# Delta rule inverse: four doubling steps on 32x32 diagonal blocks in row and column squares of the array, then two joining steps

## What was changed

Steps 1 to 4 work on the four 32x32 diagonal blocks of each matrix, stored below one another in 128 partitions and 32 columns; each block's product goes to its own rows and columns of the array, one matmul instruction per block. Extra matmuls compute the diagonal blocks of the Gram matrix into their own columns of its bank. Step 5 joins pairs of 32x32 blocks into 64x64 halves, step 6 joins the two halves, both written into a full matrix `inverse` that was zeroed once. The operands of ScalarE and VectorE become correspondingly narrower. Step 4 is followed by copies of the blocks into `inverse` and `upper`. Six level numbers of the other work are raised by one. The setup makes narrow copies of the masks.

```diff
@@ -2338,6 +2338,14 @@
 SENT_PER_TURN = 4
 
 
+BL = 32
+BLOCKS = P // BL
+HALF_P = P // 2
+SMALL_LEVELS = 4
+HALF_LEVEL = SMALL_LEVELS + 1
+JOINED = BLOCKS + 2 + 2
+
+
 def slot_turns():
 
     order, late = [[] for _ in range(TURNS1 + 1)], []
@@ -2477,7 +2485,9 @@
             level_mask = d_sb("level_mask", [P, LEVELS, P])
             low = d_sb("low", [P, LEVELS - 1, P])
             d_first = d_sb("first", [P, 2, P])
-            unit2 = d_sb("unit2", [P, 2, P])
+            unit_c = d_sb("unit_c", [P, BL])
+            low_c = d_sb("low_c", [P, SMALL_LEVELS, BL])
+            first_c = d_sb("first_c", [P, 2, BL])
             d_stats, d_mean_var, d_rstd = ([two(f"{name}{i}_", shape) for i in range(2)] for name, shape in (
                 ("stats", [P, PT, 6]), ("mean_var", [P, PT, 2]), ("rstd", [P, PT])))
             d_offset = two("offset", [P, PT])
@@ -2487,10 +2497,14 @@
             eta_v = twice("eta_v", [P, PT, D])
             gT0 = twice("gT0", [P, LP])
             gT1 = twice("gT1", [P, P])
-            g_low = twice("g_low", [P, PT, LEVELS - 1, P])
-            g_first = two("g_first", [P, PT, 2, P])
-            inv = twice("inv", [P, PT, 2, P])
-            mid = d_sb("mid", [P, 2, PT, P])
+            g_low = twice("g_low", [P, PT, SMALL_LEVELS, BL])
+            g_half = twice("g_half", [P, PT, BL])
+            g_last = twice("g_last", [P, PT, HALF_P])
+            g_first = two("g_first", [P, PT, 2, BL])
+            inv = twice("inv", [P, PT, 2, BL])
+            inverse = two("inverse", [P, PT, P])
+            upper = two("upper", [HALF_P, PT, HALF_P])
+            mid = d_sb("mid", [P, 2, PT, HALF_P])
             rest = two("rest", [P, D])
             err = d_sb("err", [P, PT, 2, D])
             y = two("y", [P, PT, D])
@@ -2518,8 +2532,22 @@
         ps_n, ps_score = bank[6], bank[7]
         ps_xT, ps_13, ps_hT, ps_y, acc = bank[0], bank[1], bank[2], bank[3], bank[4:6]
 
-        def ps_mid(u):
-            return ps_mid_err[:, u * LP:(u + 1) * LP]
+        ps_mid = ps_mid_err[:, 0:4 * HALF_P].rearrange("p (u t c) -> p u t c", u=2, t=PT)
+
+        def ps_step(u):
+
+            return ps_inv[u][:, 0:4 * BL].rearrange("p (t i c) -> p t i c", t=PT, i=2)
+
+        def ps_last(u):
+            return ps_inv[u][0:HALF_P, 0:2 * HALF_P].rearrange("p (t c) -> p t c", t=PT)
+
+        def ps_blocks(u):
+            return ps_gram[u][:, LP + P:LP + P + PT * BL].rearrange("p (t c) -> p t c", t=PT)
+
+        def rows_of(i):
+            return slice(BL * i, BL * (i + 1))
+
+        FIRST_HALF, LAST_HALF = slice(0, HALF_P), slice(HALF_P, P)
 
         def ps_err(u, t):
             return ps_mid_err[:, u * LP + t * D:u * LP + (t + 1) * D]
@@ -2572,8 +2600,8 @@
                    (gain[:, :], delta["ln_gamma"].partition_broadcast(P)),
                    (shift[:, :], delta["ln_beta"].partition_broadcast(P))]
         ALL_D_WEIGHTS = 16 * len(d_loads)
-        D_CONSTS = 6
-        GRAM = 4
+        D_CONSTS = 10
+        GRAM = 6
         CONSTS = 6
         CASTS = 2
         WEIGHTS = 3
@@ -2582,8 +2610,8 @@
         SLOT = 9
 
 
-        OFFSET, TANH, TURN_K, GRAM_V, COPY_V = 1, 2, 2, 3, 4
-        START_INVERSE = (4, 5)
+        OFFSET, TANH, TURN_K, GRAM_V, COPY_V = 2, 2, 3, 4, 5
+        START_INVERSE = (5, 6)
         STATISTICS, NORMALISE, TURN_N, SCORES = 1, 2, 3, 4
         UP = (5, 6)
         SLOTS = 1
@@ -2661,6 +2689,9 @@
                 nc.gpsimd.memset(d_half_neg[:, :], -0.5).then_inc(d_const, 1)
                 nc.gpsimd.memset(d_eps[:, :], LN_EPS).then_inc(d_const, 1)
                 nc.gpsimd.memset(spike[:, P:], 0.0).then_inc(d_const, 1)
+                for u in range(2):
+                    nc.gpsimd.memset(inverse[u][:, :, :], 0.0).then_inc(d_const, 1)
+                    nc.gpsimd.memset(upper[u][:, :, :], 0.0).then_inc(d_const, 1)
                 nc.gpsimd.tensor_copy(spike[:, 0:P], keep.ident[:, :]).then_inc(d_const, 1)
                 nc.gpsimd.iota(d_own_i[:, :], pattern=[[0, P]], base=0, channel_multiplier=1).then_inc(d_const, 1)
                 nc.gpsimd.iota(d_other_i[:, :], pattern=[[1, P]], base=0, channel_multiplier=0)\
@@ -2783,6 +2814,11 @@
 
                             pe.wait_ge(gram_left[u], p)
                         part = [kT[:, u, t * P:(t + 1) * P] for t in range(PT)]
+                        for t in range(PT):
+                            for i in range(BLOCKS):
+                                own = part[t][:, rows_of(i)]
+                                nc.tensor.matmul(ps_blocks(u)[rows_of(i), t, :], own, own, start=True, stop=True,
+                                                 skip_group_check=True)
                         nc.tensor.matmul(ps_gram[u][:, 0:LP], part[0], kT[:, u, :], start=True, stop=True)
                         nc.tensor.matmul(ps_gram[u][:, LP:LP + P], part[1], part[1], start=True, stop=True)\
                             .then_inc(gram_done[u], 1)
@@ -2791,37 +2827,87 @@
                                                    stop=True)
                     ins.then_inc(v_done, 1)
 
+                def level_ready_for(u, p, l):
+                    if l == 1:
+                        pe.wait_ge(inv_started[u], p + 1)
+                        pe.wait_ge(gram_ready[u], GRAM * (p + 1))
+                        if p:
+
+                            pe.wait_ge(err_ready, PT * p)
+                            pe.wait_ge(y_sum_ready[u], p)
+                    else:
+                        pe.wait_ge(inv_ready[u], (LEVELS - 1) * p + l - 1)
+
                 def level(p, q, l):
-                    for u in range(2):
-                        if l == 1:
-                            pe.wait_ge(inv_started[u], p + 1)
-                            pe.wait_ge(gram_ready[u], GRAM * (p + 1))
-                            if p:
-
-                                pe.wait_ge(err_ready, PT * p)
-                                pe.wait_ge(y_sum_ready[u], p)
-                        else:
-                            pe.wait_ge(inv_ready[u], (LEVELS - 1) * p + l - 1)
+
+                    for u in range(2):
+                        level_ready_for(u, p, l)
                         for t in range(PT):
-                            ins = nc.tensor.matmul(ps_mid(u)[:, t * P:(t + 1) * P], g_low[u][q][:, t, l - 1, :],
-                                                   inv[u][q][:, t, 0, :], start=True, stop=True)
+                            for i in range(BLOCKS):
+                                at = rows_of(i)
+                                ins = nc.tensor.matmul(ps_mid[at, u, t, 0:BL], g_low[u][q][at, t, l - 1, :],
+                                                       inv[u][q][at, t, 0, :], start=True, stop=True,
+                                                       skip_group_check=True)
                     ins.then_inc(mid_done, 1)
                     pe.wait_ge(mid_ready, (LEVELS - 1) * p + l)
                     for u in range(2):
                         for t in range(PT):
-                            lo = 2 * t * P
-                            ins = nc.tensor.matmul(ps_inv[u][:, lo:lo + P], inv[u][q][:, t, 1, :],
-                                                   mid[:, u, t, :], start=True, stop=True)
-                            if l < LEVELS - 1:
-                                ins = nc.tensor.matmul(ps_inv[u][:, lo + P:lo + 2 * P], mid[:, u, t, :],
-                                                       inv[u][q][:, t, 1, :], start=True, stop=True)
+                            for i in range(BLOCKS):
+                                at = rows_of(i)
+                                nc.tensor.matmul(ps_step(u)[at, t, 0, :], inv[u][q][at, t, 1, :],
+                                                 mid[at, u, t, 0:BL], start=True, stop=True, skip_group_check=True)
+                            for i in range(BLOCKS):
+                                at = rows_of(i)
+                                ins = nc.tensor.matmul(ps_step(u)[at, t, 1, :], mid[at, u, t, 0:BL],
+                                                       inv[u][q][at, t, 1, :], start=True, stop=True,
+                                                       skip_group_check=True)
+                        ins.then_inc(inv_done[u], 1)
+
+                def join_blocks(p, q, l):
+
+                    for u in range(2):
+                        level_ready_for(u, p, l)
+                        for t in range(PT):
+                            for b in range(2):
+                                one, other = rows_of(2 * b), rows_of(2 * b + 1)
+                                ins = nc.tensor.matmul(ps_mid[one, u, t, 0:BL], g_half[u][q][other, t, :],
+                                                       inv[u][q][other, t, 0, :], start=True, stop=True,
+                                                       skip_group_check=True)
+                    ins.then_inc(mid_done, 1)
+                    pe.wait_ge(mid_ready, (LEVELS - 1) * p + l)
```

(125 more changed lines are left out.)

## The computation

```python
lam = sigmoid(lam_logit)
x_act = tanh(x)                       # k and q
static_out = einsum('bld,ed->ble', x_act, W)   # v
# S_t = lam*S_{t-1} + eta * k_t (x) (v_t - lam*S_{t-1}^T k_t);  o_t = S_t^T q_t
o_dyn = gated_delta_scan(x_act, static_out, x_act, lam, eta)
y = static_out + o_dyn
out = layer_norm(y) * ln_gamma + ln_beta
```

## The kernel as it stood

| what | before |
|---|---|
| time, median of 3 runs (lowest to highest) | 4283.13 us (4281.62 to 4301.12) |
| the profiled execution's own time | 4269.29 us |
| its span | 4267.6 us |
| TensorE busy (matmul), share of the span | 3202.6 us, 75% |
| VectorE, ScalarE, GpSimd busy | 2624.5, 1592.7, 2138.0 us |
| 2900 to 3020 us, turns without sends: TensorE, VectorE, ScalarE, GpSimd busy; granted clock | 92.62, 81.80, 29.41, 22.84 of 120 us; 0.95 |
| 3040 to 3520 us, turns with sends: the same | 354.50, 344.95, 106.68, 333.10 of 480 us; 0.87 |

### Profiler output for the unedited kernel

One profiled execution on the slowest core, in us unless ns is written; L12 is line 12 of the kernel. 1 busy time (PEld: TensorE's weight loads), 2 busy tenths in 40 slices (PEclk: granted clock), 3 DMA queues, 4 the chain that ended last, 5 costly groups with the idle time before them and its releaser, 6 DMA issues. The chain is left out here.

```text
span 4267.6 us, 70521 instructions
## 1 busy us (share of the span) xinstructions
PE 3202.6 (75%) x23804; PEld 2545.3 (60%) x23804; DVE 2624.5 (61%) x7588; ACT 1592.7 (37%) x3152; POOL 2138.0 (50%) x2266
## 2 busy tenths in 40 slices
PE   5399999999969999999531467357777775999960
PEld 5277777777736666666421345256666664988850
DVE  5566767767647777777457941256677775355542
ACT  3144444444426666666210222122222221544430
POOL 0356665666444444444210047412576667676666
PEclk6599999999979999999655567679888886999985
DMA  5100000100054000000040034500011014766662
GB/s 159 35 20 18 18 23 18 23 18 18 10 220 187 1 1 1 1 1 1 18 111 0 0 65 92 112 17 1 22 35 34 30 33 131 222 212 204 202 185 58
DMA packets 230375, 273.12 MB, mean 64 GB/s; under 512 B 44138, under 2 KB 155626, under 8 KB 229994
## 3 DMA queue, kind: packets, MB, share of 16 engines
q1 hardware_dynamic: 184618, 206.62, 15.2%
q0 software_dynamic: 45440, 62.34, 6.6%
HBM read 129.17 MB, written 139.49 MB: 63 GB/s over the span
## 5 line engine op out<-in xcount | busy, mean ns | idle before, releaser
L2723 POOL DMA_INDIRECT pair_rows<-f_n,f_slots x384 | 379.7, 989 | 160.2 <-issue 108.8
L2735 POOL DMA_INDIRECT f_gath<-done_rows,f_slots x384 | 362.4, 944 | 173.0 <-issue 115.8
L418 POOL DMA_INDIRECT t_q_top<-q_rows,t_top_col x256 | 290.0, 1133 | 98.0 <-issue 68.3
L1174 POOL TENSOR_TENSOR w_qk<-w_t 128x512 f32<-128x512 f32 x128 | 162.7, 1271 | 310.4 <-DVE w_t L1511 310.4
L1406 ACT ACTIVATE w_probs<-w_masked,w_bias,w_root 128x128 f32<-128x128 f32 (+1 forms) x512 | 252.6, 543 | 73.7 <-DVE w_bias L1537 73.7
L1289 PEld LDWEIGHTS w_bank<-w_v,w_probsT 128*128 128x128 f32 x1536 | 197.6, 193 | 100.3 <-ACT w_probsT L1415 85.5
L572 PEld LDWEIGHTS t_sums<-t_v,t_probsT 128*102 128x102 f32 x2048 | 220.2, 177 | 42.6 <-issue 36.1
L733 ACT COPY t_probsT<-t_turned 128x408 f32<-128x408 f32 x256 | 126.9, 496 | 308.8 <-PE t_turned L559 308.8
L2813 PE MATMUL f_bank<-d_mid,d_inv 128*128 128x128 f32 x768 | 179.2, 332 | 70.0 <-ACT d_mid L3052 70.0
L1533 DVE CUSTOM_DVE_ANT_0 w_masked<-w_bank,w_win_mask 128x128 f32<-128x128 f32 (+1 forms) x512 | 162.3, 354 | 111.0 <-PE w_bank L1270 107.1
L572 PE MATMUL t_sums<-t_v,t_probsT 128*102 128x17 f32 x2048 | 220.9, 241 | 4.6 <-ACT t_probsT L733 4.0
(11 more groups left out here) (437 smaller groups left out, 9038.0 us busy)
## 6 DMA issues: line engine op xcount, KB each, us to landing
pair_rows<-w_zeros SPq DMA_DIRECT2D x80, 512.0 KB, 6.6
f_xg<-pair_rows SPq DMA_DIRECT2D x160, 256.0 KB
done_rows<-f_yg SPq DMA_DIRECT2D x160, 256.0 KB
q_xT<-in_xT SPq DMA_DIRECT2D x32, 256.0 KB, 2.8
q_rows<-q_q SPq DMA_DIRECT2D x32, 256.0 KB, 2.7
t_xT<-in_xT SPq DMA_DIRECT2D x32, 256.0 KB, 2.7
t_x<-in_x SPq DMA_DIRECT2D x32, 256.0 KB, 2.8
sum<-r_zeros SPq DMA_DIRECT2D x16, 512.0 KB, 5.9
```

Source lines behind the costliest of these rows:

```text
L418: pool.indirect_dma_start(out=q_top[u][0:TOP, h * HD0:(h + 1) * HD0], out_offset=None, in_=dram["q_rows"], in_offset=bass.IndirectOffsetOn ...
L1174: nc.gpsimd.tensor_tensor(qk[u][:, t, w, :], t1[u][:, r % 2, :, :].rearrange("p h c -> p (h c)"), t2[u][:, r % 2, :, :].rearrange("p h c - ...
L2723: pool.indirect_dma_start(out=keep.pair_rows[c], out_offset=bass.IndirectOffsetOnAxis(ap=slots[:, t * TOP_K + k:t * TOP_K + k + 1], axis=0 ...
L2735: pool.indirect_dma_start(out=gath[t % GATHERED][:, k, :], out_offset=None, in_=keep.done_rows[c], in_offset=bass.IndirectOffsetOnAxis(ap= ...
```

## Forecast, written ahead of the run

It took a chain of small steps over four engines to bound turns without sends and GpSimd to bound sending turns; 35 us plus 33 us, less some microseconds of setup copies, made 61 us, so 4222 us, range 4190 to 4268 us.

## Measured

New time over old: 0.9859, so faster.

| what | before | after |
|---|---|---|
| time, median (lowest to highest), 4 runs each | 4286.23 us (4281.62 to 4301.12) | 4228.17 us (4223.64 to 4233.88) |
| ratio after / before, 95% interval | | 0.9859 (0.9831 to 0.9888) |
| span of the profiled execution | 4267.6 us | 4221.9 us |
| TensorE, VectorE, ScalarE, GpSimd busy | 3202.6, 2624.5, 1592.7, 2138.0 us | 3061.9, 2564.7, 1566.0, 2146.5 us |

The account below looks back on a forecast made before the run.

Parts of the forecast that it names:

- its sum: Whole kernel: 35 us from turns without sends plus 33 us from sending turns, less some microseconds of setup copies, 61 us in all.
- Sending turns, 3 us each, 33 us in all: About eleven turns in which GpSimd also sends 24 rows, taken as limited by GpSimd: 3 us less each.
- 1.4 us of waiting for VectorE's statistics: GpSimd's idle time per sending turn until VectorE's statistics are ready; claimed to go entirely.
- about half of the 4.0 us for the slots: GpSimd's wait for the slots per sending turn; about half claimed to go, with statistics now ahead of the offsets.
- Turns without sends, 7 us each for five turns: Five turns of 42.4 us, a chain of small steps over four engines: net 7 us less each, 35 us.
- some microseconds of setup: Added copies in the setup, taken off the forecast gain as some microseconds.
- the narrower subtractions and copies: Inverse steps, 128x512 to 128x128: 0.68 and 0.58 us become some 0.26 each; about 2.5 and 1.8 us leave the chain.
- TensorE's small products: Steps 1 to 4: four times the products, smallest traced 27 ns against about 0.11 us for a full one; no change counted.
- The masks of the Gram matrix: Masking the Gram matrix, four times 0.95 us in a turn without sends, halves: 1.7 us less.
- The 1.6 us lost to tanh ahead of the third copy: Turns without sends: later offsets put tanh ahead of the third copy, a loss of 1.6 us.
- The side not taken: A 32x32 product costs 0.11 us like a full one: turns about 64 us, kernel about 4570 us; chance of slower 0.08.

## Afterwards

### Why the prediction was right, and where its sum was not

The time forecast, 4222 us with a range of 4190 to 4268, met 4228.17 us, and its main idea holds for the kernel after: there are two kinds of turns, with and without GpSimd's sends, and they have different limits. That its sum, 61 us, came so near to the 58 measured is in part luck, as terms left out made up for terms that were too large.

**The main cause.** The kernel is 58 us faster through two things, of which the second pays only with the first. The smaller steps alone, with all other work in its old places, gave 21 us (4262.13 against 4283.21 us). Moving the other pair's work one step later, the six raised numbers, took a further 34 us off the smaller steps (4228.17), and put 34 us on the full ones (4317.02). In the turns without sends the raised numbers took the small-step turn from 41.2 to 38.4 us, and the full-step turn from 42.3 to 45.3 us. A turn that sends rows is as long as the longer of GpSimd's loop and the inverse's chain. The later places shorten GpSimd's loop, since VectorE takes the group's statistics and makes the slots (where the rows are sent) before it waits for GpSimd's offsets. But they also let tanh start later, so that it comes onto the chain ahead of the third step's copy on ScalarE, and they put the last start of the inverse, 1.4 us, behind step 6. With full steps GpSimd then waited 4.2 us at a time for the inverse (33.4 us in 8 waits) and the turn grew from 48.1 to 49.8 us. With small steps that wait came only twice in ten turns, and the turn fell to 45.4 us.

**Sending turns, 3 us each, 33 us in all: near, but not by the terms counted.** They gave 2.7 us each, 29.9 us. The forecast took GpSimd as their limit in the kernel before and counted 1.4 us of waiting for VectorE's statistics and about half of the 4.0 us for the slots. The limit was wrong: the chain of a sending stretch before ran over the inverse, and GpSimd waited for the inverse's outputs in every such turn but the last. Two waits for statistics went, not one, that for the outputs' statistics (16.4 us in ten turns) and that for the group's (14.3 us): together from 3.1 to 0.6 us a turn. The slots gave less than it looks. In an ordinary turn their wait fell from 4.0 to 2.2 us, but 1.0 of these 1.8 us is only GpSimd's own two operations ahead of it, which took 1.21 and 2.52 us instead of 0.29 and 2.40. With the offsets alone taken first again, sending turns went back from 45.4 to 46.9 us and the kernel to 4245.00 us. What the forecast also left out is that the same move would have been a loss without the smaller steps.

**Turns without sends, 7 us each for five turns: too large.** Four measured turns gave 3.9 us each, and what precedes them in the stage 6.8 us, so 22.4 us where 35 were forecast, less some microseconds of setup.

- The step that failed most is that all of the narrower subtractions and copies, 2.5 and 1.8 us, comes off the chain. Their durations were right, 0.28 and 0.26 us where 0.26 was estimated. But with copies and subtractions made 512 wide again, 4.8 us of work, a turn grew by 1.7 us only. The chain after runs from 2924 to 2935 us over GpSimd's normalisations and ScalarE's f_n (the normalised rows of the next layer), and steps 1 and 2 hide behind them: once a chain is shortened, its parallel branch takes over, and the rest of the saving is lost.
- TensorE's small products were counted at 27 ns and as no change. They were cheaper: a small step's two parts took 0.65 and 1.08 us (medians), a full step's 1.22 and 2.05, which is 1.5 us less in each of four steps that the sum did not have. Issuing each of them twice cost 4.9 us a turn for 384 instructions, 13 ns each. The Trainium skill, "TensorEngine Tiling (Array Packing)", Key Properties, says that different tiles can load weights and multiply in parallel. The trace agrees: the 32 instructions of a step's first part took 0.62 us, 19 ns each, against 0.11 us for a full one (eight in 0.91 us), of which a quarter of the columns alone would leave 28 ns (an estimate).
- The masks of the Gram matrix were counted at 1.7 us less; VectorE's time for them fell by 1.3 us a turn (58.0 to 37.0 us in 16 turns).
- The 1.6 us lost to tanh ahead of the third copy was wrong for these turns. ScalarE takes tanh ahead of that copy in both kernels; later offsets only delay it. Taking the offsets first again left the turns at 38.3 us. f_n, which needs GpSimd's power anyway, comes last on ScalarE there.
- Work the forecast did not price: the copies of blocks into the full matrix, 38.8 us of VectorE in 16 turns (26.9 us for `inverse`, 11.9 us for `upper`), and 512 instructions for the blocks of the Gram matrix, 12.5 us of TensorE. With the six old numbers the copies stood on the chain, 2.4 us; in the changed kernel they run beside TensorE's Gram and value products of the other pair.
- The granted clock fell in these turns from 0.94 to 0.77 (2890 to 3000 us). The same two shared-expert products took 0.86 us on the chain before and 2.00 us on the one after, where the clock granted was 0.50 (2912.6 to 2915.9 us), that is at the lower of the two levels, 1.2 instead of 2.4 GHz. In such a turn TensorE now waits twice, 3.9 us ahead of step 2 and 3.4 us ahead of the second part of step 3. Over 16 turns the unchanged transposing, Gram, value and shared-expert products were busy for 182.5 instead of 146.0 us, 2.3 us a turn. How much of it lies on the chain is not shown: filling TensorE's waits with idle products left the clock at 0.77 and the turns at 38.4 us. In two kernels with small steps, turns of one kind took 37.3 us at 0.82 and 38.9 at 0.76, or 38.1 and 38.6 us at 0.81 and 40.3 at 0.75, so some of it does.

**The side not taken**, that a 32x32 product costs as much as a full one, 0.11 us, and the kernel 4570 us, fell with the 13 to 19 ns above. It was a real risk all the same: with the products doubled the kernel took 4281.42 us, and all of the gain was gone.

### What to carry to other kernels

Where two loops of nearly equal length share a turn, a change of order is worth something only for the loop that is the longer one at that moment; try it again after each change of the steps, as the same six numbers cost 34 us on the large steps and gave 34 us on the small ones. Before calling an engine the limit of a turn, look whether the chain runs over it: GpSimd was busy for most of a sending turn before, and the chain went over the inverse. Size a shortened chain against its next parallel branch before multiplying savings by the number of steps: here widths worth 4.8 us a turn on paper were worth about 2. Small diagonal products in squares of the array are cheap (13 to 19 ns an instruction in fp32), but VectorE's copies of 32x64 blocks cost 0.21 us each, three quarters of a subtraction of 128x128.

### What the runs showed that was not expected

The small products are cheaper than any product traced before, and still TensorE was not out of the matter: issuing each of them twice cost 53 us in the kernel (4281.42 - 4228.17).

The granted clock did not follow TensorE's busy time: in the kernel whose TensorE waits were filled with idle products it was busy for 84% of a stretch (92.52 of 110 us) at 0.77, in the kernel before for 79% (86.88 of 110 us) at 0.94.

GpSimd's small operations took longer while VectorE ran its long slot operations. The addition on 128x4 values took 0.20 us in a turn without sends and 1.21 us in a sending turn, the power 1.01 and 2.52 us, on the timeline of the kernel after (in a sending turn of the kernel before 0.29 and 2.40 us):

```profile
2931.40 0.20 POOL L2743 TENSOR_TENSOR f_rstd<-f_mean_var,f_eps 128x4 f32<-128x4 f32 x1
2931.68 1.01 POOL L2746 TENSOR_TENSOR f_rstd<-f_rstd,f_half_neg 128x4 f32<-128x4 f32 x1
...
3054.41 1.21 POOL L2743 TENSOR_TENSOR f_rstd<-f_mean_var,f_eps 128x4 f32<-128x4 f32 x1
3055.70 2.52 POOL L2746 TENSOR_TENSOR f_rstd<-f_rstd,f_half_neg 128x4 f32<-128x4 f32 x1
```

That the two engines hinder each other there was read from these durations and not tried.
